# Sandwich layer on eight cores: the steps of the weight preparation put further apart

**Profiler page.** One profiled execution on the slowest core, in us unless ns is written; L12 is line 12 of the kernel. 1 busy time (PEld: TensorE's weight loads), 2 busy tenths in 40 slices (PEclk: granted clock), 3 DMA queues, 4 the chain that ended last, 5 costly groups with the idle time before them and its releaser, 6 DMA issues.

```text
span 1182.9 us, 16722 instructions; the slowest of 8 cores (1173.8 to 1182.9 us)
## 1 busy us (share of the span) xinstructions
PE 1087.7 (92%) x5733; PEld 516.2 (44%) x5733; DVE 597.4 (51%) x936; ACT 424.7 (36%) x760; POOL 16.0 (1%) x33
## 2 busy tenths in 40 slices
PE   2868686598899999999999999999999999999997
PEld 1323233354344544454444544454444544444443
DVE  3676668886744345344433534343544464444333
ACT  4555558872343114321342124321441233113300
POOL 0000000001000000000000000000000000000000
PEclk9887877599899999999999999999999999999999
DMA  6433325745512231223102411134103410220011
GB/s 210 143 107 95 119 90 171 225 131 143 173 38 54 72 107 36 36 72 114 47 1 55 143 36 36 36 85 130 37 1 89 126 54 1 72 71 36 2 38 69
DMA packets 27382, 97.63 MB, mean 83 GB/s; under 512 B 3469, under 2 KB 3725, under 8 KB 27300
## 3 DMA queue, kind: packets, MB, share of 16 engines
q1 hardware_dynamic: 23332, 84.23, 21.4%
q0 software_dynamic: 3728, 12.25, 5.5%
q10 hardware_dynamic: 240, 0.07, 0.0%
HBM read 87.79 MB, written 17.31 MB: 89 GB/s over the span
## 4 chain that ended last, share of the span: by engine, by line
PE 83%; DVE 7%; issue 5%; DMA 2%; ACT 2%; SPq 1%; DVEq 0%; ACTq 0%
PE fcb L436 36%; PE pjp L448 34%; DVE below L1147 2%; PE pjp L499 2%; DMA identf<-ident 1%; PE xp L448 1%; PE xp L488 1%; DVE r L1097 1%; PE xp L585 1%; PE xp L546 1%; PE fcb L448 1%; PE pt L422 1%; DVE tern L1157 1%; DVE below L1153 1%; ACT rpp L805 1%
## 5 line engine op out<-in xcount | busy, mean ns | idle before, releaser
L436 PE MATMUL fcb<-xnT,Sfc 128*128 128x512 bf16 x2048 | 474.5, 390 | 1.7 <-DVE r L1097 1.4
L448 PE MATMUL pjp<-Spj,r 128*128 128x512 fp8e4 x1920 | 426.7, 382 | 0.0
L1097 DVE TENSOR_TENSOR r<-fcb,rpp 128x512 bf16<-128x512 f32 x256 | 176.5, 690 | 270.7 <-ACT rpp L805 270.5
L436 PEld LDWEIGHTS fcb<-xnT,Sfc 128*128 128x128 bf16 x2048 | 200.9, 100 | 242.4 <-issue 24.4
L448 PEld LDWEIGHTS pjp<-Spj,r 128*128 128x128 bf16 x1920 | 185.8, 98 | 222.4 <-issue 8.2
L805 ACT ACTIVATE rpp<-fcb,hsc 128x512 f32<-128x512 f32 x256 | 176.1, 689 | 253.3 <-PE fcb L436 252.5
L1069 DVE TENSOR_TENSOR stg<-pjp,oscb 128x512 f32<-128x512 f32 x60 | 41.3, 688 | 163.3 <-PE pjp L448 163.3
L1157 DVE SCALAR_TENSOR_TENSOR tern<-stg,thr,below 128x1024 bf16<-128x1024 f32 x64 | 82.2, 1284 | 7.0 <-DVE below L1153 0.5
L796 ACT ACTIVATE xnT<-pt 128x1024 bf16<-128x1024 bf16 x32 | 32.7, 1021 | 141.3 <-PE pt L422 141.3
L779 ACT ACTIVATE lv<-mv,cvecs 128x1 f32<-128x1 f32 x64 | 18.9, 296 | 148.9 <-DVE mv L1049 80.9
L499 PE MATMUL pjp<-identb,tern 128*128 128x128 bf16 x512 | 51.2, 259 | 21.2 <-DVE tern L1157 12.9
(11 more groups left out here) (131 smaller groups left out, 476.5 us busy)
## 6 DMA issues: line engine op xcount, KB each, us to landing
stg<-wfc SPq DMA_DIRECT2D x32, 512.0 KB, 3.5
stg<-wpj SPq DMA_DIRECT2D x32, 512.0 KB, 4.5
out<-stg SPq DMA_DIRECT2D x32, 512.0 KB, 2.9
stg<-x SPq DMA_DIRECT2D x31, 512.0 KB, 4.2
xs<-x SPq DMA_DIRECT2D x29, 512.0 KB, 4.1
lrow<-ctx POOLq DMA_DIRECT2D x5, 512.0 KB, 3.6
wsl<-wk POOLq DMA_DIRECT2D x4, 512.0 KB, 5.1
wsl<-wq POOLq DMA_DIRECT2D x4, 512.0 KB, 6.3
```

Source lines behind the costliest of these rows:

```text
L436: mm = te.matmul(fcb[n % 3][:, 0:TT], s_fc[:, dci * HF + hc * 128:dci * HF + hc * 128 + 128], xnT[:, dci * TT:(dci + 1) * TT], start=(dci ...
L448: mm = te.matmul(dst, r2[:, hc * TT + s * 128:hc * TT + s * 128 + 128], s_pj[:, hc * D + half * 512: hc * D + half * 512 + 512], start=(hc ...
L1097: ve.tensor_tensor(r2[:, hc * TT:(hc + 1) * TT], fcb[n % 3][:, 0:TT], rpp[n % 2][:], ALU.mult).then_inc(v_r2, 1)
```

**Timings so far.**

| what | value |
|---|---|
| median of 3 runs | 1182.61 us |
| profiled execution, its time / its span | 1184.45 / 1182.9 us |
| PE, DVE, ACT busy | 1087.7, 597.4, 424.7 us |
| PE busy from 40 to 80 us, granted clock | 31.41 of 40 us, 0.79 |
| PE busy from 200 to 240 us, granted clock, bytes moved | 24.41 of 40 us, 0.56, 219 GB/s |
| PE busy from 400 to 1180 us, granted clock | 774.94 of 780 us, 1.00 |
| low-rank product `xp<-gfold,uTs`, PE | 64 matmuls, 27.2 us busy |

**Reference program.**

```python
def _bitlinear(x, w_latent):
    scale = clip(mean(abs(w_latent), axis=1, keepdims=True), 1e-05, None)
    tern = clip(round(w_latent / scale), -1.0, 1.0)
    return x @ (tern * scale).T          # value of the straight-through form
h = _bitlinear(x, w_fc) + gate * (x @ v.T @ fast_b.T @ u.T)   # w_fc 4096 x 1024, rank 16
r = maximum(h, 0.0)
y = _bitlinear(r * r, w_proj)                                 # w_proj 1024 x 4096

x = x + layernorm(attention(layernorm(x)))
x = x + layernorm(ffn(layernorm(x)))
```

**Change tried.** Distances in the preparation loop, slots and waits.

In step n of the preparation loop PE now runs the transposes of unit n, the transposes of u, `fc(0, n-2)` and then `low_rank(n+3)`; ACT runs `relu(0, n-3)` and DVE `square(0, n-3)`. The thresholds of a group (`group`) are computed one step earlier, at n % 4 == 0. The two row buffers `xs` serve as weight slots 7 and 8 during the preparation (9 slots instead of 7, and `abssum` runs 7 units ahead instead of 6), so x rows 4 and 5 are loaded at its end. The load of `identf` has a semaphore of its own, `v` lies in `r2` instead of a slot, and `norm1` is split into `stats1` and `apply1`.

```diff
-NSLOT = 7
-AHEAD = 6
+NSLOT = 9
+AHEAD = 7
...
-            stg += [psb(f"stg{i}", [128, D], F32) for i in range(4, NSLOT)]
+            stg = xy + [psb(f"stg{i}", [128, D], F32) for i in range(3)] + xs
...
-        vsb = stg[NSLOT - 1][0:16, :]
+        vsb = r2[0:16, 4 * D:6 * D].bitcast(F32)
...  SyncE
-            wload(4)
-            wload(5)
-            sync.dma_start(identf[:], t_id[:, :]).then_inc(d_us, 16)
-            sync.wait_ge(p_g, 1)
-            for n in range(NSLOT - 1, NUNIT):
-                if n == 12:
-                    load(xs[0], 4, d_xs[0])
-                    load(xs[1], 5, d_xs[1])
+            for n in range(4, 7):
                 wload(n)
+            sync.dma_start(identf[:], t_id[:, :]).then_inc(d_idf, 16)
+            sync.wait_ge(v_xn, 1)
+            wload(7)
+            sync.wait_ge(v_xn, 2)
+            for n in range(8, NUNIT):
+                wload(n)
+            sync.wait_ge(v_ab, NUNIT - 2)
+            load(xs[0], 4, d_xs[0])
+            sync.wait_ge(v_ab, NUNIT - 1)
+            load(xs[1], 5, d_xs[1])
...  TensorE
-            for i in range(3):
-                turn(i)
+            turn(0)
+            turn(1)
             ut(0)
             te.wait_ge(a_g, 1)
             low_rank(0)
+            turn(2)
             turn(3)
             low_rank(1)
             te.wait_ge(a_xt, NSUB)
             for n in range(NUNIT):
-                if n + 2 < NFU:
-                    low_rank(n + 2)
                 unit(n)
-                if 1 <= n <= HCN:
-                    fc(0, n - 1)
                 if n % GRP == 1 and n + 3 < NFU:
                     ut(n // GRP + 1)
-                if n > NFU and n % GRP == 2:
+                if 2 <= n < HCN + 2:
+                    fc(0, n - 2)
+                if n == 0:
+                    low_rank(2)
+                if n + 3 < NFU:
+                    low_rank(n + 3)
+                if n > NFU and n % GRP == 3:
                     out_scale((n - NFU) // 4)
...  ScalarE
+            settled(sc.activation(lv1[:, 0:1], cvec[:, 0:1], AF.Ln))
...
+            ut_copy(0)
             turned(2)
-            ut_copy(0)
...
                 evac(n)
+                if n % GRP == 1 and n + 3 < NFU:
+                    ut_copy(n // GRP + 1)
                 if n == NFU + 15:
                     out_scale(0)
-                if 1 <= n <= HCN:
-                    relu(0, n - 1)
-                if n % GRP == 1 and n + 3 < NFU:
-                    ut_copy(n // GRP + 1)
+                if 3 <= n < HCN + 3:
+                    relu(0, n - 3)
...  VectorE
-            norm1(0)
-            norm1(1)
-            norm1(2)
-            ve.wait_ge(d_us, 32)
+            stats1(0)
+            stats1(1)
+            apply1(0)
+            apply1(1)
+            stats1(2)
+            apply1(2)
+            ve.wait_ge(d_us, 16)
             group(0)
...
-                if 1 <= n <= HCN:
-                    square(0, n - 1)
-                if n % GRP == 1 and n + 3 < NFU:
+                if 3 <= n < HCN + 3:
+                    square(0, n - 3)
+                if n % GRP == 0 and n + 4 < NFU:
                     group(n // GRP + 1)
...
+                    if j == 0 and s == 0:
+                        ve.wait_ge(a_osc, 2)
+                        scaled(0, 0)
                     if more and s < 3:
                         norm1(i + 4 + s)
```

More of the change, by code:

```diff
@@ L115, in build_nc @@
         rthr = sbuf("rthr", [128, NFU], F32)
-        stg = [sbuf(f"stg{i}", [128, D], F32) for i in range(4)]
+        xy = [sbuf(f"xy{i}", [128, D], F32) for i in range(4)]
         with ExitStack() as pctx:
             psb = lambda n, s, dt: pctx.enter_context(nc.sbuf_tensor(n, s, dt))
-            stg += [psb(f"stg{i}", [128, D], F32) for i in range(4, NSLOT)]
+            stg = xy + [psb(f"stg{i}", [128, D], F32) for i in range(3)] + xs
             below = [psb(f"below{i}", [128, D], BF16) for i in range(2)]
@@ L182, in build_nc @@
         eps_p = cvec[:, 3:4]
-        vsb = stg[NSLOT - 1][0:16, :]
+        vsb = r2[0:16, 4 * D:6 * D].bitcast(F32)
         x0 = [r2[:, 2 * D * k:2 * D * k + 2 * D].bitcast(F32)
               for k in range(2)]
-        xr = stg[0:2]
-        yy = stg[2:4]
+        xr = xy[0:2]
+        yy = xy[2:4]
         ctxT3 = ctxT[:, 0:DCN * CN].rearrange("p (c t) -> p c t", t=CN)
@@ L206, in build_nc @@
         d_us = sem("d_us")
+        d_idf = sem("d_idf")
         d_x0 = [sem("d_x00"), sem("d_x01")]
@@ L418, in turn @@
                     te.wait_ge(a_xt, i)
-                if i == 3:
+                if i == 2:
                     te.wait_ge(a_ut, 1)
@@ L470, in ut @@
                 te.wait_ge(v_us, g + 1)
-                te.wait_ge(a_xt, NSUB if g > 0 else 3)
+                te.wait_ge(a_xt, NSUB if g > 0 else 2)
                 if g > 0:
@@ L505, in out_scale @@
                 if q == 0:
+                    te.wait_ge(d_idf, 16)
                     te.wait_ge(v_r2, HCN)
@@ L990, in _ @@
             abssum(5)
+            abssum(6)
             for n in range(NUNIT):
@@ L1035, in settled, with rows1, stats1, apply1 @@
                 ve.wait_ge(v_own, own[0])
-            def norm1(i):
+            def rows1(i):
+                return x0[i - 2] if i in (2, 3) else xs[i % 2][:]
+            def stats1(i):
                 if i in (2, 3):
-                    src = x0[i - 2]
                     ve.wait_ge(d_x0[i - 2], 16)
                 else:
-                    src = xs[i % 2][:]
                     ve.wait_ge(d_xs[i % 2], 16 * (i // 2 + (i < 2))
                                + (16 if i == NI - 2 else 0))
-                ve.bn_stats(st6[:, 0:6], src[:, 0:512])
-                settled(ve.bn_stats(st6[:, 6:12], src[:, 512:1024]))
+                if i > 0:
+                    ve.wait_ge(v_x1, i)
+                ve.bn_stats(st6[:, 0:6], rows1(i)[:, 0:512])
+                settled(ve.bn_stats(st6[:, 6:12], rows1(i)[:, 512:1024]))
                 ve.bn_aggr(mv1[:, 2 * i:2 * i + 2], st6[:]).then_inc(v_x1, 1)
+            def apply1(i):
                 ve.wait_ge(a_x1, i + 1)
@@ L1052, in norm1 @@
                     ve.wait_ge(p_xt, i - 1)
-                ve.tensor_scalar(xn[i % 2][:], src,
+                ve.tensor_scalar(xn[i % 2][:], rows1(i),
                                  mv1[:, 2 * i:2 * i + 1], rs1[:, i:i + 1],
                                  ALU.subtract, ALU.mult).then_inc(v_xn, 1)
+            def norm1(i):
+                stats1(i)
+                apply1(i)
             def scaled(i, half):
@@ L1271, in _ @@
                             norm1(i + 7)
-                    if j == 0 and s == 0:
-                        ve.wait_ge(a_osc, 2)
-                    scaled(i + s, 0)
+                    if j > 0 or s > 0:
+                        scaled(i + s, 0)
                     if j > 0:
```

**Estimate beforehand.** The prediction took DVE to bound the w_fc units once the hole goes, and PE the unchanged tiles. Gains of 40 us (w_fc), 4 us (start) and 4 us (w_proj) sum to 48 us: 1135 us, between 1120 and 1153 us.

**Outcome.** New time over old: 0.968, so faster.

The changed kernel takes 1145.07 us (median of 6 runs) where the kernel before takes 1182.61 us; the ratio is 0.968 with a 95% interval of 0.9666 to 0.9693. The profiled execution took 1145.17 us, its slowest core a span of 1143.6 us.

What follows compares the result with a forecast made beforehand.

Steps and rivals of the forecast that it cites:

- A hole at the boundary of each group of four units, and DVE as the limit without it: w_fc units: DVE and PE wait at each group boundary; without that, DVE sets 3.8 us a unit.
- Half rate as a consequence of the hole: w_fc units: behind the hole PE runs slowly, eight matmuls taking 3.43 us; this should go with the hole.
- One or two steps of slack for product, relu and square: w_fc units: this slack, together with thresholds a step earlier, should remove the hole and what follows from it.
- 40 us for the w_fc units: The 32 w_fc units take 122 us instead of 162, a gain of 40 us.
- 4 us at the start: Start: DVE no longer needs the identity's load, for which it waited 4.58 us; 4 us gained.
- 4 us in the w_proj units from deeper slots: w_proj units gain little, loads and ACT being near their limits; some 4 us from deeper slots.
- The other side: w_fc units: TensorE stays slow, 5.40 us a unit, 11 us lost, about 1190 us; given little, slower with 0.03.

**Why the prediction was right, and where its terms were off.**

The main cause of the 37.5 us (1182.61 to 1145.07 us) is one edit: DVE computes the thresholds of a group one step earlier. Two kernels that differ in nothing else show it. Both have the slots, the start and the end of the changed kernel, and the first product, relu and square one unit behind, as before the change: with late thresholds the kernel took 1180.1 us, with early ones 1142.3 us, 37.8 us less. The kernel before took 1183.7 us beside them. Late thresholds with the larger distances gave 1179.34 us. What the early thresholds would bring on the seven slots of the kernel before, no run shows.

Two views of the kernel before at one boundary between groups of four units show what the first two points below rest on. Its timeline, the last sum and the thresholds that read it:

```profile
78.64 0.19 ACT L814 ACTIVATION_READ_ACCUMULATOR absd<-stg 128x1 f32 x1
...
80.78 1.28 DVE L1157 SCALAR_TENSOR_TENSOR tern<-stg,thr,below 128x1024 bf16<-128x1024 f32 x1
81.99 0.68 DVE L1097 TENSOR_TENSOR r<-fcb,rpp 128x512 bf16<-128x512 f32 x1
82.59 0.16 DVE L1107 TENSOR_SCALAR thr<-wsum 128x4 f32<-128x4 f32 x1
```

PE in the 4 us behind that boundary's hole (stretch, length, busy, clock, DMA share, GB/s):

```profile
85.00:89.00 4.00, 3.67 (x15) 0.53 0.01 2
```

- **A hole at the boundary of each group of four units, and DVE as the limit without it: right.** The forecast was 3.31 us a unit plus the thresholds, 3.8 us with losses, 122 us for 32 units. The trace after has 121.35 us on its slowest core and 118.5 us by the median core. DVE takes its instructions in order. In the kernel before, the sums that a group's thresholds need were complete at 78.83 us, but the thresholds came at 82.59 us, behind a cut and a square that DVE worked through without a gap. From there DVE had nothing to do until the thresholds had gone through the transposes of u, a copy and the low-rank product: it waited 2.46 us. One step earlier they stand in front of the next cut and square, 3.31 us of work for DVE, and that way passes while DVE is busy: in the groups of 14.29 us DVE waits for no other engine. (The Trainium skill, "TensorE: Matmul & The Clock Gate", on the architecture of the array, calls the VectorE and ScalarE queues strictly first in, first out; the trace agrees: the thresholds, ready at 78.83 us, started behind the square at 82.59 us.)
- **Half rate as a consequence of the hole: right, and the larger part of what these units lost.** Before, PE was busy 0.38 of 4 us at a boundary, and the eight matmuls of the first product behind it took 3.4 us, at a granted clock of 0.53 over 4 us, about the 1.2 GHz level; later in a group they took 1.73 us (at 154.31 us of the span), the 2.4 GHz level. Filling the hole of the kernel before with 24 matmuls whose result nobody reads kept the granted clock at 1.00 behind it and took the kernel from 1183.7 to 1166.26 us. By the median of eight cores the w_fc units fell from 155.25 to 132.3 us by the clock alone, and the changed kernel, without the wait, has 118.5 us: 23.0 us and 13.8 us. For a group this is 20.3, 16.94 and, undisturbed, 14.29 us. In the kernel's time, which is that of the slowest core, only 17.4 us of the 23.0 us show: the w_proj units behind became 1.1 us longer, and on the slowest core the clock fell once more, behind the last boundary. (The same page of the Trainium skill, "HAM oscillation — how this bites in real kernels", tells of a kernel whose waits between bursts of matmuls put the engine back to the low rate each time; the hole, left open and filled, shows it here.)
- **One or two steps of slack for product, relu and square: a share of the gain that they did not have.** The forecast put the gain down to early thresholds and slack together. The slack makes no difference that the runs resolve with late thresholds, 1179.34 against 1180.1 us, and brings nothing with early ones: without it the kernel took 1142.3 us, with it 1145.07 us. With it PE waits 2.18 us at a boundary, without it 0.45 us.
- **40 us for the w_fc units: 36.7 us.** The step multiplied a middle group's pace, 5.07 us a unit, by all 32 units and got 162 us. The section took 157.99 us on the slowest core and 155.25 us by the median: on the slowest the first group, with no hole ahead of it, took 16.7 us and the last 18.9 us, not 20.3 us.
- **4 us at the start: 0.8 us.** The wait for the identity matrix's load, 4.58 us, did go, and the thresholds came 5.5 us earlier on the profiled cores. But the change also moved PE's third set of row transposes behind the transposes of u and the first low-rank product, ACT copies that set ahead of the scale of row block 3, and DVE waited 3.79 us for that scale. The first cut came 2.5 us earlier between the two slowest cores, and 0.8 us by the median of eight. The cause is read from the trace, and was not tried by itself.
- **4 us in the w_proj units from deeper slots: 1.1 us by the median core.** The forecast named loads and ACT as the limits, but the fullest engine was DVE, 37.38 of 42 us before. With the rest of the change in place and thresholds and distances as before, this section took 79.1 us against 81.6 us: slots, lead and the order at the end were worth 2.5 us. DVE then went from its first cut to its last in 72.7 to 72.8 us on every core, where it had taken 74.3 to 75.6 us; there was not more to win there. In the changed kernel two more squares of 0.69 us slid into the section from the w_fc units and took part of it back.
- **The other side, TensorE at half rate throughout the w_fc units: did not come.** From 40 to 160 us the granted clock was between 0.91 and 0.96, where it had been 0.79.

By the median core the sections gained 0.8, 36.7, 1.1 and, in the tiles, 0.5 us, 39.1 us in all, against 48 us forecast. The direction and the mechanism held. Each of three terms was some 3 us too large: a section priced by its middle, a start whose next wait was not looked for, and a limit that was named without comparing the engines' busy times.

**What to carry to other kernels.**

Where a small, early-known result (a threshold, a scale) must pass through other engines and come back, do not leave it in its engine's program behind work that it does not need. Moved in front of that work, its way passes while the engine is busy: here that one move was worth 37.8 us, deeper buffers and the rest about 3.6 us, and larger distances nothing. Price a hole in TensorE's work by more than its length: here the slow matmuls behind the holes cost the w_fc units 23.0 us, more than the 13.8 us that the change then won by ending the waits. Before multiplying a pace, read the section's own start and end, and for each section ask which engine is busiest there. Compare a short section on all cores and not on one: the start's gain was 2.5 us between two cores and 0.8 us over eight.

**What the runs showed of the hardware.**

Work that computes nothing can shorten a kernel: 2.78 us of matmuls whose result nobody reads, at each of seven boundaries, took 17.4 us off. And dips of the same length do not always have the same effect: in the changed kernel PE stood 2.18 us before the transposes of u at 82.76 and at 97.05 us. After the first the granted clock stayed at 1.00 and the next eight matmuls took 1.83 us. After the second they took 2.55 us and the clock was 0.50 in the 4 us that followed. The kernel with the filled holes shows the same: PE waited 1.14 or 1.15 us at each of the last six boundaries of the profiled core, and behind the last alone, at 145.25 us, the granted clock fell to 0.50. What tells such dips apart, the runs do not show.
